# Storing the last units of a graph-convolution layer one by one, with another share of the normalising

### What is the reference?

```python
h0 = jnp.einsum('bnf,fg->bng', input, W[0])
h1 = jnp.einsum('bnf,fg->bng', input, W[1])
m = adj > 0
idx = jnp.cumsum(m.reshape(-1).astype(jnp.int32)) - 1
A = jnp.where(m, e[0][idx].reshape(adj.shape), NEG)
A = jax.nn.softmax(A, axis=1)
M = jnp.eye(adj.shape[0], dtype=A.dtype)
out = jnp.einsum('ij,bjg->big', A * M, h0) + jnp.einsum('ij,bjg->big', A * (1.0 - M), h1)
x = layernorm(x + out + bias[None, None, :], axis=-1)     # over the last axis
```

### Which lines change?

The stores of the groups q = 0 to 5 stay. Units 12 to 15 are each stored by themselves by SyncE, unit 16 too, and unit 17 in two halves, one by SyncE and one by ScalarE as before. GpSimd normalises one batch of units 13, 14 and 15 alone; unit 12 is normalised by ScalarE in all four batches (the fourth behind the square root of unit 14), and unit 16 by VectorE in both batches, ahead of the inversion for unit 17. GpSimd computes no shift for unit 16 any more.

```diff
@@ -164,7 +164,7 @@
 
         LATE = 11
 
-        BY_POOL = (12, 13, 14, 15, 16)
+        BY_POOL = (13, 14, 15)
 
 
         BANK = (3, 2, 0, 1)
@@ -195,21 +195,24 @@
                     sp.dma_start(w_sb[:, :, :], W.rearrange("w f g -> f w g")).then_inc(w_in, 16)
             for g in range(2, NG):
                 sp.dma_start(xs[:, g], x_v[g]).then_inc(x_in[g], 16)
-            for q in range(NQ - 1):
+            for q in range(NQ - 2):
                 sp.wait_ge(normed_s, T * (q + 1))
                 if by_pool(T * (q + 1)) > 0:
                     sp.wait_ge(normed_p, by_pool(T * (q + 1)))
                 sp.dma_start(out_v[q], xb[:, q]).then_inc(stored, 16)
+
+            for u in range(T * (NQ - 2), LAST - 1):
+                q, t, b0, nb = UNITS[u]
+                sp.wait_ge(normed_s, u + 1)
+                if by_pool(u + 1) > 0:
+                    sp.wait_ge(normed_p, by_pool(u + 1))
+                sp.dma_start(out_v[q][:, b0:b0 + nb, t], xb[:, q, b0:b0 + nb, t, :]).then_inc(stored, 16)
             q = NQ - 1
-            sp.wait_ge(normed_s, LAST - 1)
-            sp.wait_ge(normed_p, by_pool(LAST - 1))
-            sp.dma_start(out_v[q][:, 0:2], xb[:, q, 0:2, :, :]).then_inc(stored, 16)
-            sp.wait_ge(normed_s, LAST)
-            sp.wait_ge(normed_p, by_pool(LAST))
+            sp.wait_ge(normed_v, 2)
             sp.dma_start(out_v[q][:, 2:4, 0], xb[:, q, 2:4, 0, :]).then_inc(stored, 16)
-            sp.wait_ge(normed_v, 2)
+            sp.wait_ge(normed_v, 4)
             sp.dma_start(out_v[q][:, 3, 1], xb[:, q, 3, 1, :]).then_inc(stored, 16)
-            sp.wait_ge(stored, 16 * (NQ + 3))
+            sp.wait_ge(stored, 16 * (NQ - 2 + 7))
 
         @block.gpsimd
         def _(pool):
@@ -282,7 +285,7 @@
             pool.wait_ge(diag_row_ok, 1)
             for g in range(Z_HEAD):
                 scale_by_diagonal(g)
-            for u in range(NU - 1):
+            for u in range(NU - 2):
                 for g in ADD_AT.get(u, ()):
                     add_bias(g)
                 if u in Z_AT:
@@ -290,9 +293,7 @@
                 if u == 13:
                     split_last()
                 shift_of(u)
-                if u == 13:
-                    normalise(12)
-                if u in BY_POOL and u != 12:
+                if u in BY_POOL:
                     normalise(u)
 
         @block.scalar
@@ -371,8 +372,9 @@
             copy_h_hi(NG - 1)
             copy_h_last()
             deviation(13)
-            normalise(12, range(on_act(12)))
+            normalise(12, range(3))
             deviation(14)
+            normalise(12, range(3, 4))
             normalise(13, range(2))
             deviation(15)
             normalise(13, range(2, on_act(13)))
@@ -380,9 +382,8 @@
             deviation(16)
             normalise(15, range(on_act(15)))
             deviation(LAST)
-            normalise(16, range(on_act(16)))
             q = NQ - 1
-            act.wait_ge(normed_v, 1)
+            act.wait_ge(normed_v, 3)
             act.dma_start(out_v[q][:, 2, 1], xb[:, q, 2, 1, :]).then_inc(stored, 16)
 
         @block.tensor
@@ -610,12 +611,19 @@
                 aggregate(u)
                 if u < EARLY:
                     invert(u)
+
+            def normalise(u):
+                q, t, b0, nb = UNITS[u]
+                dve.wait_ge(var_ok, u + 1)
+                dve.wait_ge(rstd_ok, u + 1)
+                for b in range(nb):
+                    dve.tensor_scalar(xb[:, q, b0 + b, t, :], xb[:, q, b0 + b, t, :], mv[:, u, b, 0:1],
+                                      rstd[:, u, b:b + 1], ALU.subtract, ALU.mult).then_inc(normed_v, 1)
+
+
+            normalise(LAST - 1)
             invert(LAST)
-            q, t, b0, nb = UNITS[LAST]
-            dve.wait_ge(rstd_ok, NU)
-            for b in range(nb):
-                dve.tensor_scalar(xb[:, q, b0 + b, t, :], xb[:, q, b0 + b, t, :], mv[:, LAST, b, 0:1],
-                                  rstd[:, LAST, b:b + 1], ALU.subtract, ALU.mult).then_inc(normed_v, 1)
+            normalise(LAST)
 
 
 # ---- launch: one core; inputs and outputs as the reference has them ----
```

### What did one profiled run look like?

The page is one execution under the profiler, slowest core; times in us unless marked ns, Lnnn a source line. Parts: engine busy times, 40 slices in busy tenths (PEclk is TensorE's granted clock), DMA queues, the critical chain, the costliest instruction groups (busy, mean ns, idle before and its releaser), DMA issues.

```text
span 71.8 us, 1475 instructions
## 1 busy us (share of the span) xinstructions
PE 64.9 (90%) x453; PEld 57.4 (80%) x453; DVE 52.4 (73%) x205; ACT 50.6 (70%) x120; POOL 52.7 (73%) x88
## 2 busy tenths in 40 slices
PE   3999999999999999999999999999999999999000
PEld 1347999899999999898989899898989989998000
DVE  1099789685395959759494979758797779999740
ACT  0735786899536984699988759599595926997820
POOL 5500019469999989799996949999798938699840
PEclk9999999999999999999999999999999999999995
DMA  0879799993000000800340061008003400080394
GB/s 5 258 238 307 263 322 367 348 348 112 0 0 0 0 5 3 289 14 0 121 171 0 0 238 59 0 0 284 17 0 127 165 0 0 5 290 2 126 333 126
DMA packets 9339, 8.87 MB, mean 124 GB/s; under 512 B 498, under 2 KB 9204, under 8 KB 9332
## 3 DMA queue, kind: packets, MB, share of 16 engines
q1 hardware_dynamic: 9184, 8.72, 36.2%
q10 hardware_dynamic: 148, 0.07, 0.4%
HBM read 4.59 MB, written 4.19 MB: 122 GB/s over the span
## 4 chain that ended last, share of the span: by engine, by line
PE 74%; DVE 8%; DMA 5%; SPq 3%; ACT 2%; issue 1%; POOL 1%; POOLq 1%; DVEq 0%
PE ps_o L435 28%; PE ps_o L447 18%; PE ps_h L409 17%; PE ps_x L399 8%; DMA xs<-in_x_dram 5%; DVE stats L587 3%; DVE xb L580 2%; SPq L193 2%; ACT ex L344 2%; PE ps_o L493 1%; DVE neg_logit L559 1%; DVE neg_max L561 1%; POOLq L41 1%; DVE mv L593 1%; PE ps_o L496 1%
## 5 line engine op out<-in xcount | busy, mean ns | idle before, releaser
L325 ACT ACTIVATE xb<-xb,shift,rstd 128x128 f32<-128x128 f32 x57 | 23.9, 484 | 4.4 <-POOL shift L257 3.6
L240 POOL TENSOR_TENSOR xb<-xs,bias_sb 128x512 f32<-128x512 f32 x16 | 20.4, 1286 | 7.8 <-DVE late L556 7.7
L246 POOL TENSOR_TENSOR xt<-xt,diag_row 128x512 f32<-128x512 f32 x16 | 20.3, 1278 | 1.6 <-ACT diag_row L350 1.6
L447 PE MATMUL ps_o<-w_diff,xt 128*128 128x128 f32 x128 | 17.2, 275 | 0.0
L580 DVE SCALAR_TENSOR_TENSOR xb<-ps_o,rinv,xb 128x512 f32<-128x512 f32 (+1 forms) x18 | 12.4, 686 | 5.5 <-PE ps_o L447 3.2
L447 PEld LDWEIGHTS ps_o<-w_diff,xt 128*128 128x128 f32 x128 | 15.8, 192 | 0.1
L409 PE MATMUL ps_h<-w_sb,xt 128*128 128x128 f32 x112 | 14.8, 275 | 0.0
L587 DVE BATCH_NORM_STATS2 stats<-xb 128x6 f32<-128x128 f32 x64 | 14.0, 280 | 0.2
L409 PEld LDWEIGHTS ps_h<-w_sb,xt 128*128 128x128 f32 x112 | 13.9, 192 | 0.3
L306 ACT ACTIVATE xt<-ps_x 128x512 f32<-128x512 f32 x16 | 9.4, 587 | 5.9 <-PE ps_x L399 5.8
L435 PE MATMUL ps_o<-h_hi,at_hi 128*128 128x512 f32 (+1 forms) x36 | 11.8, 409 | 0.0
(11 more groups left out here) (81 smaller groups left out, 57.7 us busy)
## 6 DMA issues: line engine op xcount, KB each, us to landing
xs<-in_x_dram SPq DMA_DIRECT2D x14, 256.0 KB, 6.3
out_dram<-xb SPq DMA_DIRECT2D x7, 512.0 KB, 2.9
xs<-in_x_dram SPq DMA_DIRECT2D x4, 128.0 KB, 3.4
adj_sb<-in_adj_dram SPq DMA_DIRECT2D x1, 256.0 KB, 2.7
out_dram<-xb SPq DMA_DIRECT2D x1, 256.0 KB, 2.2
w_sb<-in_L_gnn_W_dram SPq DMA_DIRECT2D x1, 128.0 KB, 3.5
out_dram<-xb SPq DMA_DIRECT2D x1, 128.0 KB, 1.9
out_dram<-xb ACTq DMA_DIRECT2D x1, 64.0 KB, 1.8
```

Of the source, the lines that this page charges most:

```text
L240: pool.tensor_tensor(xb[:, q, half:half + 2, :, :].rearrange("p b t f -> p (b t) f"), xs[:, g, :, :, :].rearrange("p b t f -> p (b t) f"), ...
L246: pool.tensor_tensor(xt[:, g, :, :, :].rearrange("p b t n -> p b (t n)"), xt[:, g, :, :, :].rearrange("p b t n -> p b (t n)"), diag_row[:, ...
L325: ins = act.activation(xb[:, q, b0 + b, t, :], xb[:, q, b0 + b, t, :], ACT.Identity, bias=shift[:, u, b:b + 1], scale=rstd[:, u, b:b + 1])
L447: ins = pe.matmul(mix_bank(u)[:, j, :], xt[:, 2 * q + b // 2, b % 2, t, :], w_diff[:, :], start=False, stop=not last, skip_group_check=True)
```

### How long did it take before?

| | us |
|---|---|
| median of 3 runs | 73.52 (73.48 to 73.91) |
| the profiled execution | 73.57 |
| its span in the profile | 71.8 |
| TensorE busy | 64.9 (90% of the span) |
| VectorE busy | 52.4 (73%) |
| ScalarE busy | 50.6 (70%) |
| GpSimd busy | 52.7 (73%) |

### Did it help?

The kernel now needs 1.2% less time.

The kernel with the change takes 72.74 us (median of 6 runs), the kernel before 73.50 us (median of 6). The ratio is 0.9875, 95% interval 0.9836 to 0.9914: 1.25% faster. One of the six runs of the changed kernel fell into the chip's slower state (74.84 us) and is left out of the ratio, which compares the other five, with a median of 72.62 us, with the kernel before. The profiled execution took 72.48 us with a span of 70.7 us; that of before took 73.57 us with 71.8 us.

A forecast was written before the change was run, and what follows sets the result against it. The end was taken as bound by GpSimd's late batch of the last unit but one and a second issue behind its store; 0.59 us won and 0.15 lost give 73.52 less 0.44 = 73.08 us, range 72.7 to 73.55.

The forecast's parts named there:

- what held the last issue: End of kernel: last store, issued at 69.67 us, queues behind the previous store, which waits for GpSimd's batch ending at 69.17.
- GpSimd's relief: Taking unit 12's batch from GpSimd: claimed to move its later shifts about 0.44 us forward, off the path to the end.
- 0.15 us were counted as lost: VectorE at the end: inversion starts at about 68.36 instead of 68.21 us, so the last unit is normalised 0.15 later.
- the 0.44 us forecast: Whole gain at the end of the span: 0.15 us lost and 0.59 won, span ending near 71.36.
- the same 2.13 us: Time from last store's issue to end of span: 71.8 - 69.67 = 2.13 us before, taken as unchanged after.
- the earlier store of unit 12: Transfers near the end: 256 KB goes at about 65.2 us, instead of 512 KB at about 66.6, leaving queues emptier.
- short lines: Final stores, strongest way to slower: 512 B lines halve the rate to about 172 GB/s, time about 74.3 us; slower 0.06.
- a change within 1%: Outcome for the whole kernel's time, given chance 0.74, against 0.2 for faster by over 1% and 0.06 for slower.

### Why was the prediction wrong?

All times here are told from A, the moment at which VectorE ends the statistics of the last unit. From VectorE's first residual add to A it is 48.65 to 48.67 us in every trace; only the start of that add differs.

**The main cause of the 1.25%.** The end is the later of two things plus 0.8 us: the moment at which the last store is issued and its data come out, and the moment at which the data ahead of it have drained. Before, both stood close together. The last store was issued at A + 1.95 us, held by GpSimd's late batch of the last unit but one; and the last megabyte could not begin before A - 0.2 us, since units 12 and 13 were stored together, and needs 3.3 us. The change moves both: the last issue to A + 1.30, and 256 KB of the megabyte out ahead of the rest, so that the end comes at A + 3.44 instead of A + 4.08 us. Either half alone gains next to nothing. With VectorE taking the last unit but one, and the stores and GpSimd's batch of unit 12 as before, the kernel took 0.999 of the time before (0.9949 to 1.003), end at A + 3.98; with the stores unit by unit and the old normalising, 0.9982 (0.9947 to 1.0016), end at A + 4.02. With the whole change but units 12 and 13 stored together again, 0.9981 (0.9947 to 1.0014), end at A + 4.08.

**Right: what held the last issue.** The prediction said that the last store queues behind the store of the last unit but one, which waits for GpSimd, and that VectorE has an idle half microsecond to take that batch. In the trace after, VectorE fills that gap (67.17 to 67.75 us) and the store of the last unit but one leaves at 67.78, well ahead of the last at 68.56.

**The step that failed: GpSimd's relief was called off the path, and 0.15 us were counted as lost.** The prediction let the inversion for the last unit slip by 0.15 us, to A + 0.64, put the last issue at A + 1.51, and gave nothing for taking GpSimd's batch of unit 12 away. The inversion started at A + 0.40, which is earlier than before (A + 0.49) and not later, and the last issue at A + 1.30. As 2.14 us followed it, nearly the 2.13 assumed, these 0.21 us are the difference between the 0.44 us forecast and the 0.64 us found behind A. About 0.08 of them were counted as lost too high: with the whole change except that GpSimd kept its batch of unit 12, VectorE began on the last unit but one at A - 0.09 us and not at A + 0.03, the inversion started at A + 0.50, and the last issue came at A + 1.43. The other 0.13 us are the relief: freed of that batch, GpSimd gave ScalarE the shift of unit 15 earlier, and ScalarE took the last square root at A + 0.03 instead of A + 0.19. At the end of the span the relief is worth more: where GpSimd kept that batch, the end came at A + 3.71 and the kernel took 0.9933 of the time before (0.9899 to 0.9967). That is 0.27 us of the 0.64: 0.13 in the issue, and the rest in stores that leave earlier (unit 12's at A - 2.72 instead of A - 2.09, unit 15's at A + 0.07 instead of A + 0.46).

**Right by luck: "the same 2.13 us" behind the last issue.** It was 2.14 us after. But the prediction took this as given and counted the earlier store of unit 12 as a mere side effect, whereas it is the condition for it: with the old stores and the same last issue (A + 1.29 us) it was 71.9 - 69.27 = 2.63 us, and the end was at A + 3.92. With the new stores, but GpSimd keeping its batch of unit 12, it was 2.28 us. A last issue pulled forward by 0.65 us would have run into the data of the 512 KB store. The number to compute was there: 1 MB at about 340 GB/s from A - 0.2 us ends at about A + 2.9, plus the way from the last data to the end.

The Trainium skill, page "DMA: Bandwidth & Descriptors", section "Anatomy of one DMA — SWDGE (gpsimd) path", puts a fixed cost of about 2.0 us on a DMA issued on GpSimd's path, most of it the receipt of the last write. These stores are issued by SyncE, so the figure is not theirs: before and after the change the last one took 1.7 us from its issue to its landing, and 2.13 and 2.14 us to the end of the span. Nor is the receipt most of it here: the landing came about 0.4 us behind the last data.

**The danger named, short lines.** The prediction feared that 512-byte lines might halve the rate. While the queues were full, stores in 1 KB lines moved at 344 GB/s (mean from A - 0.05 to A + 2.05 us before the change) and stores of single units in 512-byte lines at 285 (A - 0.05 to A + 2.5 after it): a loss of about a sixth. The 768 KB left to send when unit 12 is gone thus take 2.85 us (A - 0.2 to A + 2.65), where 1 MB without a hole took 3.3.

The same page of the Trainium skill, section "Bandwidth", gives the rule to batch transfers to 1 MiB or more, beside loads issued by GpSimd. No run here shows an effect of size apart from that of the lines: with the whole change but units 14 and 15 stored together, two stores of 256 KB each moved at 290 GB/s in 512-byte lines and at 332 in 1 KB lines. At the end of this kernel the start of the data counts for more than their rate, and the smaller stores win by 0.48 us.

**The size.** Forecast was a gain of 0.44 us, to 73.08, and a change within 1% was held likeliest. By the ratio the gain is 0.92 us of 73.50 (0.63 to 1.2); the two traces show 0.64 of it behind A, just within that interval. The cause of the remaining 0.28 us stays open: the first residual add started anywhere between 18.60 and 19.65 us in ten traces, one of each kernel, long ahead of anything that the change touches, and the trace after the change is the earliest of them.

### What carries over to other kernels?

Where a kernel ends in stores, work out two ends and take the later: the last issue plus its way with nothing queued ahead (here 2.1 us), and the data still to send, from the first moment at which they can leave, at the rate of the trace. Moving only one of two bounds that stand some 0.15 us apart gives at most that, so a part that looks worthless alone need not be worthless in the whole. A big store close to the end can be worth cutting at the point where its first half is ready, as here (0.48 us), even at a lower rate per byte; and an engine called "off the path" should be followed to the next engine that waits for it.

### What did the runs show of the hardware?

- From the last data of the last store to the end of the span it was about 0.8 us in all ten traces, whatever stood in the queues before.
- SyncE's issue of a store is not of one length: 0.34 to 0.37 us mostly, 0.44 to 0.51 us often, and 0.78 us once (with the whole change but units 12 and 13 stored together, at 68.39 us). Short and long ones stand in the same trace while other stores are moving (0.46 us at 67.78 and 0.34 us at 68.56 after the change), so what makes them long stays open.
- With nothing else in the queues, data begin about 0.9 us behind the start of an issue: after the change unit 12's store was issued at 64.54 us and its data show from about 65.4 us on; before it the 512 KB store was issued at 66.61 us and its data show from about 67.5 us on.
- Stores in 512-byte lines moved at 285 GB/s, those in 1 KB lines at 344, with the queues full.
